# Dense expert groups with channels on partitions, routing shares read back spread over partitions, and a second group routed inside the cross attention

## What was changed

- A dense unit is now a pair of experts for all 512 tokens of the group. The gate and up weights are the stationary operand and the tokens the moving one, so the hidden values come out as [128 channels of two experts, 512 tokens], the layout which the down products take as they are. The four transposes and ScalarE's copy of each unit are gone. There are still 32 units for each dense group.
- The shares now vary along the free axis and by expert. They are transposed once for a group ([64 experts, 512 tokens]), stored to DRAM, and read back for each unit as two rows spread over 64 partitions each (256 KB a unit) into a ring of four buffers.
- Group 1 is routed in the cross attention as well as group 0. The transposes and logits of groups 2 and 3 also move there, and the first unit's gate and up products go between the attention's last steps.
- Routing, ranks and slots of the other groups move to earlier units. GpSimd applies the shares of the first 8 units, not 10. Nine blocks are combined in the rounds, not eight, and the late combinations are placed by `combine_step`. A dense group's result is added once, for 512 tokens.

```diff
-BLOCK_UNITS = 8
-GROUP_UNITS = GB * BLOCK_UNITS
-SHARED_FROM = GROUP_UNITS
+EXPERT_PAIRS = E // 2
+SHARED_FROM = EXPERT_PAIRS
 LAST_FROM = SHARED_FROM + G
-UNITS = LAST_FROM + GROUP_UNITS
+UNITS = LAST_FROM + EXPERT_PAIRS
 BEFORE_ROUNDS = LAST_FROM
-POOL_UNITS = 10
+POOL_UNITS = 8
+SHARE_SLOTS = 4
...
+    return (k >= SHARED_FROM) + min(max(0, k - SHARED_FROM), G) + (k >= UNITS)
+
+
+ROUND_COMBINES = 9
+
+
+def combine_step(n):
+
+    if n < GB * 3:
+        return LAST_FROM + n - ROUND_COMBINES
+    return min(LAST_FROM + 7 + 13 * (n - GB * 3) // 5, UNITS + 1)
...
+def shares_of(m, k):
+
+    return m.share_slots[k >= LAST_FROM][dense_before(k) % SHARE_SLOTS]
...
+        self.shares_t = Count(attention["transposed"], 3 * B)
+        self.shares_s = Count(attention["inputs_t"], 3 * B)
+        self.shares_out = Count(attention["packed"], 3 * 48 * B)
+        self.shares_in = [Count(attention[f"loaded{k}"], 40 * B) for k in range(SHARE_SLOTS)]
+
+    def wait_shares_in(self, engine, k):
+
+        d = dense_before(k)
+        wait(engine, self.shares_in[d % SHARE_SLOTS], 16 * (d // SHARE_SLOTS) + 16)
...
+            engine.wait_ge(self.unit_shares, dense_before(k) - POOL_UNITS + 1)
         else:
-            engine.wait_ge(self.unit_shares, k - POOL_UNITS + 1)
+            engine.wait_ge(self.unit_products, k + 1)
 ROUTE_STEPS = 16
+SHARES_ROUND = 2
 EARLY_ROUTES = 3
...
-            tokens, columns = m.xf[g][:, 128 * q:128 * q + 128], slice(512 * n, 512 * n + 512)
-            nc.tensor.matmul(gates, tokens, m.gate_up[:, 0, columns], start=True, stop=True)
-            nc.tensor.matmul(ups, tokens, m.gate_up[:, 1, columns], start=True, stop=True).then_inc(s.unit_in, 1)
+            g, p = place_of(k)
+            columns = slice(128 * p, 128 * p + 128)
+            nc.tensor.matmul(gates, m.gate_up[:, 0, columns], m.xf[g], start=True, stop=True)
+            nc.tensor.matmul(ups, m.gate_up[:, 1, columns], m.xf[g], start=True, stop=True).then_inc(s.unit_in, 1)
         else:
             tokens = m.xf[k - SHARED_FROM]
             nc.tensor.matmul(gates, m.shw[:, 0, :], tokens, start=True, stop=True)
             nc.tensor.matmul(ups, m.shw[:, 1, :], tokens, start=True, stop=True).then_inc(s.unit_in, 1)
-    def unit_turn(k):
-        s.wait_shared(pe, k)
-        wait(pe, s.unit_hidden, dense_before(k))
-        for p in range(4):
-            last = nc.tensor.transpose(m.bank[2][:, 128 * p:128 * p + 128], m.h[:, k % 2, 128 * p:128 * p + 128], m.ident[:])
-        last.then_inc(s.unit_t, 1)
+    def turn_shares(g):
+        misc_read()
+        pe.wait_ge(m.s.route, ROUTE_STEPS * g + ROUTE_STEPS)
+        for q in range(GB):
+            last = nc.tensor.transpose(m.misc[0:E, q * 128:q * 128 + 128], m.w[g][:, q * E:q * E + E], m.ident[:])
+        last.then_inc(s.shares_t.semaphore, 1)
+        due["shares"] += 1
     def unit_out(k):
         if is_dense(k):
-            g, q, n = place_of(k)
-            pe.wait_ge(s.unit_hidden, dense_before(k) + 1)
-            if n == 0:
-                wait(pe, s.unit_added, added_before(k))
-            for p in range(4):
+            g, p = place_of(k)
+            s.wait_shared(pe, k)
+            for q in range(GB):
                 for half in range(2):
-                    rows, e = slice(F * half, F * half + F), BLOCK_UNITS * n + 2 * p + half
+                    rows, e = slice(F * half, F * half + F), 2 * p + half
                     out = m.out_bank[half][:, 128 * q:128 * q + 128].rearrange("p (a c) -> p a c", a=2)
-                    last = nc.tensor.matmul(out, turned_hidden(m, k)[rows, 128 * p:128 * p + 128],
-                                            m.down[rows, :, F * e:F * e + F], start=n == 0 and p == 0,
-                                            stop=n == BLOCK_UNITS - 1 and p == 3)
+                    last = nc.tensor.matmul(out, m.h[rows, k % 2, 128 * q:128 * q + 128], m.down[rows, :, F * e:F * e + F],
+                                            start=p == 0 and q == 0, stop=p == EXPERT_PAIRS - 1 and q == GB - 1)
         else:
             s.wait_shared(pe, k)
             wait(pe, s.unit_added, added_before(SHARED_FROM) + max(0, k - SHARED_FROM - 1))
...
+            turn_shares(DENSE[1])
         if n == NR - 1:
             pe.wait_ge(s.tiles_s, 2 * NR)
             unit_in(BEFORE_ROUNDS)
...
             down(n)
     def tail(b, c):
-        if (b, c) == (27, 0):
+        if (b, c) == (24, 0):
             transpose_inputs(0)
-        if (b, c) == (28, 0):
+        if (b, c) == (24, 3):
             logits(0)
-        if (b, c) == (29, 2):
+        if (b, c) == (25, 2):
             transpose_inputs(1)
-        if (b, c) == (30, 2):
+        if (b, c) == (26, 2):
             logits(1)
+        if (b, c) == (29, 3):
+            turn_shares(0)
+        if (b, c) == (30, 1):
+            transpose_inputs(2)
+        if (b, c) == (30, 3):
+            logits(2)
+        if (b, c) == (31, 1):
+            transpose_inputs(3)
+        if (b, c) == (31, 3):
+            logits(3)
+
+    def gap(n):
+        if n == 0:
+            pe.wait_ge(s.weights_in, m.expert_loads)
+            unit_in(0)
...
+        if k == 11:
+            table(0)
+        if k in (14, 16):
+            transpose_inputs(6 + (k - 14) // 2)
+        if k in (15, 17):
+            logits(6 + (k - 15) // 2)
...
-    def units(first, end, begin):
-
-        if begin:
-            unit_in(first)
-            logits(2)
-            transpose_inputs(3)
+    def units(first, end):
+
         for k in range(first + 1, end + 1):
             if k < end:
                 unit_in(k)
-            if begin and k == 1:
-                logits(3)
-            if is_dense(k - 1):
-                unit_turn(k - 1)
             if first == 0:
                 routing(k - 1)
             if k > first + 1:
                 unit_out(k - 2)
     def run():
-        pe.wait_ge(s.weights_in, m.expert_loads)
-        transpose_inputs(2)
-        units(0, BEFORE_ROUNDS, True)
+        pe.wait_ge(s.tables_in, m.tables_loads)
+        ranks(1)
+        units(0, BEFORE_ROUNDS)
         tiles_in(0)
         unit_out(BEFORE_ROUNDS - 1)
         for n in range(NR):
             body(n)
         wait(pe, s.low_tiles, NR)
         wait(pe, s.high_tiles, NR)
-        units(BEFORE_ROUNDS, UNITS, False)
+        units(BEFORE_ROUNDS, UNITS)
         unit_out(UNITS - 1)
-    return tail, run
+    return tail, gap, run
...
+    def keep_shares(g):
+        wait(act, s.shares_t, DENSE.index(g) + 1)
+        nc.scalar.copy(m.turned_shares[DENSE.index(g)], m.misc[0:E, :]).then_inc(s.shares_s.semaphore, 1)
...
-    def unit_hidden(k):
-        act.wait_ge(s.unit_t, dense_before(k) + 1)
-        wait(act, s.unit_out, k - 1)
-        nc.scalar.copy(turned_hidden(m, k), m.bank[2][:]).then_inc(s.unit_hidden, 1)
...
+        if (b, c) == (30, 0):
+            keep_shares(0)
+        if (b, c) == (30, 2):
+            copy_inputs(2)
+        if (b, c) == (31, 0):
+            keep_logits(2)
+        if (b, c) == (31, 2):
+            copy_inputs(3)
     def gap(n):
         if n == 0:
-            second_scores()
-        if n == 1:
-            act.wait_ge(m.s.stats, 2 * B + 1)
-            normalise(2)
-            normalise(3)
+            keep_logits(3)
+            pair_scores(2)
...
     def run():
-        copy_inputs(2)
-        keep_logits(2)
-        copy_inputs(3)
-        keep_logits(3)
-        pair_scores(2)
         units(0, BEFORE_ROUNDS)
         for n in range(NR):
...
-        wait(dve, s.unit_out if not is_dense(k - 2) else s.unit_t, 0 if k < 2 else k - 1 if not is_dense(k - 2) else dense_before(k - 1))
+        wait(dve, s.unit_out, k - 1)
         if k == BEFORE_ROUNDS:
             dve.wait_ge(s.hidden_t, NR)
         ups = m.unit_banks[k % 2][1]
         product.then_inc(s.unit_products, 1)
         if k < POOL_UNITS:
             return
-        dve.wait_ge(s.unit_products, k + 1)
         if is_dense(k):
-            g, q, n = place_of(k)
-            dve.wait_ge(m.s.route, ROUTE_STEPS * g + ROUTE_STEPS)
-            hidden = m.h[:, k % 2, :].rearrange("p (e f) -> p e f", f=F)
-            at = E * q + BLOCK_UNITS * n
-            nc.vector.tensor_tensor(hidden, hidden, m.w[g][:, at:at + BLOCK_UNITS].unsqueeze(2).broadcast_to([128, BLOCK_UNITS, F]),
-                                    ALU.mult).then_inc(s.unit_shares, 1)
-        else:
-            nc.vector.memset(m.tmp[:, 7:8], 0.0).then_inc(s.unit_shares, 1)
+            dve.wait_ge(s.unit_products, k + 1)
+            s.wait_shares_in(dve, k)
+            nc.vector.tensor_tensor(m.h[:, k % 2, :], m.h[:, k % 2, :], shares_of(m, k), ALU.mult).then_inc(s.unit_shares, 1)
...
-    def first_scores():
-
-        dve.wait_ge(s.scores, 1)
+    def first_scores(g):
+
+        dve.wait_ge(s.scores, g + 1)
         link(nc.vector.tensor_scalar(m.sg[:], m.sg[:], 1.0, None, ALU.add))
         link(nc.vector.reciprocal(m.sg[:], m.sg[:]))
     def tail(b, c):
```

(300 more changed lines are left out.)

8 lines of the change are left out of this document (1 added, 7 removed).

## What the kernel has to compute

```python
shared = jax.nn.silu(x @ sg_w.T) * (x @ su_w.T) @ sd_w.T
logits = x @ gate_w.T
scores = jax.nn.sigmoid(logits) + gate_bias
group_scores = scores.reshape(T, G, E // G).max(axis=-1)          # E = 64 experts in G = 8 groups
_, sel_groups = lax.top_k(group_scores, TG)                       # TG = 4
...
topk_w, topk_i = lax.top_k(masked_scores, K)                      # K = 6 experts for each token
topk_w = topk_w / (topk_w.sum(axis=-1, keepdims=True) + 1e-08)
comb = jnp.zeros((T, E), x.dtype).at[jnp.arange(T)[:, None], topk_i].add(topk_w)
h = jax.nn.silu(jnp.einsum('th,eih->eti', x, eg_w)) * jnp.einsum('th,eih->eti', x, eu_w)   # i = 64
routed = jnp.einsum('eti,ehi,te->th', h, ed_w, comb)
return (shared + routed).reshape(B, S, H)
```

## Baseline

| | us |
|---|---|
| median of 3 runs | 1974.95 |
| lowest, highest | 1974.84, 1983.9 |
| the profiled execution's own time | 1978.06 |
| its span | 1976.3 |
| busy TensorE / VectorE / ScalarE / GpSimd | 1788.3 / 1354.5 / 1222.0 / 865.3 |
| mean granted clock of TensorE (1 is full speed) | 0.959 |

### Profiler output for the unedited kernel

One profiled execution on the slowest core, in us unless ns is written; L12 is line 12 of the kernel. 1 busy time (PEld: TensorE's weight loads), 2 busy tenths in 40 slices (PEclk: granted clock), 3 DMA queues, 4 the chain that ended last, 5 costly groups with the idle time before them and its releaser, 6 DMA issues.

```text
span 1976.3 us, 47055 instructions
## 1 busy us (share of the span) xinstructions
PE 1788.3 (90%) x16052; PEld 1441.5 (73%) x16113; DVE 1354.5 (69%) x3951; ACT 1222.0 (62%) x2903; POOL 865.3 (44%) x1134
## 2 busy tenths in 40 slices
PE   6999999999999999997409999999987898989998
PEld 4777778888888888885208788887764565979765
DVE  5667667777766666665897677775675767646566
ACT  4676567777777777775774666677764332656432
POOL 3555444444444444430001655532201477747674
PEclk8999999999999999999759999999998999989999
DMA  6533490000000000000003344445630012757521
GB/s 184 178 110 117 130 348 10 2 2 2 2 2 2 2 2 1 2 2 1 1 0 91 107 116 123 126 130 172 177 95 1 26 50 95 260 188 256 178 57 48
DMA packets 135925, 167.63 MB, mean 85 GB/s; under 512 B 16829, under 2 KB 112253, under 8 KB 135549
## 3 DMA queue, kind: packets, MB, share of 16 engines
q1 hardware_dynamic: 120316, 140.93, 23.3%
q0 software_dynamic: 9216, 18.89, 3.0%
q10 hardware_dynamic: 6160, 4.78, 0.7%
HBM read 82.06 MB, written 82.74 MB: 83 GB/s over the span
## 4 chain that ended last, share of the span: by engine, by line
PE 76%; DVE 10%; ACT 4%; issue 4%; SPq 2%; DMA 2%; POOL 1%; ACTq 0%; DVEq 0%; POOLq 0%
PE score_banks L285 7%; PE bank L1000 6%; PE bank L1016 6%; PE score_banks L989 5%; PE bank L941 5%; PE bank L942 4%; PE bank L943 4%; PE bank L296 4%; PE score_banks L267 4%; PE score_banks L2103 3%; PE score_banks L2073 3%; PE bank L305 2%; PE score_banks L1816 1%; PE score_banks L2121 1%; PE bank L2121 1%
## 5 line engine op out<-in xcount | busy, mean ns | idle before, releaser
L1439 POOL TENSOR_TENSOR pw<-ew,rw 128x410 f32<-128x410 f32 x256 | 222.5, 870 | 369.1 <-DVE rw L1289 369.1
L465 ACT ACTIVATE pt<-score_banks 128x512 f32<-128x512 f32 (+1 forms) x384 | 229.7, 600 | 112.6 <-PE score_banks L285 111.9
L1153 ACT ACTIVATE ew<-score_banks,nmax 128x205 f32<-128x205 f32 x512 | 217.8, 435 | 103.1 <-DVE nmax L1282 101.9
L579 DVE TENSOR_REDUCE nmx<-score_banks 128x4 fp32r<-128x512 f32 (+1 forms) x288 | 171.6, 596 | 122.1 <-PE score_banks L267 118.5
L285 PE MATMUL score_banks<-q_pack,k_diag 128*128 128x128 f32 (+1 forms) x1536 | 236.5, 277 | 0.4
L731 POOL TENSOR_SCALAR_AFFINE_SELECT pt<-pt 128x512 f32<-128x512 f32 x256 | 164.6, 644 | 165.0 <-ACT pt L465 165.0
L285 PEld LDWEIGHTS score_banks<-q_pack,k_diag 128*128 128x128 f32 (+1 forms) x1536 | 188.1, 179 | 45.8 <-issue 36.2
L267 PE MATMUL score_banks<-k_diag,q_pack 96*128 96x512 f32 (+1 forms) x384 | 187.1, 489 | 2.6 <-DMA k_diag<-k_rows 1.4
L1162 ACT COPY pwt<-bank 128x512 f32<-128x512 f32 x256 | 150.3, 587 | 46.8 <-PE bank L1000 46.8
L2698 POOL DMA_INDIRECT yk<-slots_out,idx x144 | 140.7, 977 | 71.9 <-issue 42.0
L2686 POOL DMA_INDIRECT slots_in<-xh,idx x144 | 144.0, 1000 | 58.2 <-issue 43.6
(11 more groups left out here) (448 smaller groups left out, 4638.5 us busy)
## 6 DMA issues: line engine op xcount, KB each, us to landing
slots_in<-zero SPq DMA_DIRECT2D x2, 8704.0 KB, 41.3
xr<-slots_in SPq DMA_DIRECT2D x34, 512.0 KB
slots_out<-yr SPq DMA_DIRECT2D x34, 512.0 KB, 3.2
q_rows<-q_hi SPq DMA_DIRECT2D x96, 128.0 KB, 2.7
q_pack<-q_rows SPq DMA_DIRECT2D x32, 384.0 KB
experts<-in_experts SPq DMA_DIRECT2D x25, 320.0 KB, 3.8
q_rows<-q_lo SPq DMA_DIRECT2D x48, 128.0 KB, 2.9
k_diag<-k_rows SPq DMA_DIRECT2D x64, 96.0 KB
```

The source lines that it names most:

```text
L465: nc.scalar.activation(m.pt[0:a.keys, c, :, :].rearrange("p h t -> p (h t)"), m.flip[c % 2][0:a.keys, :], ACT.Exp).then_inc(s.exped.semaph ...
L579: nc.vector.tensor_reduce(m.nmx[:, b % 2, :, 0, c], m.score[c % 2][:, 0:HC * a.columns].rearrange("p (h k) -> p h k", h=HC)[:, :, 0:a.keys ...
L1153: last = nc.scalar.activation(m.ew[:, n % 2, h, :], score_bank(m, n, h), ACT.Exp, bias=m.nmax[:, n // 2, 2 * (n % 2) + h:2 * (n % 2) + h + 1],
L1439: nc.gpsimd.tensor_tensor(m.pw[:, n, :, :], m.ew[:, n % 2, :, :], m.rw[:, n % 2, :].unsqueeze(2).broadcast_to([128, 2, KW]), ALU.mult)\
```

## Timing with the edit

The edit cost 5.8% of the run time.

The changed kernel takes 2093.42 us (median of 4 runs, 2077.52 to 2095.09) against 1974.89 us before: the ratio is 1.058, 95% interval 1.051 to 1.064. It is slower by 118.5 us between the medians, where 1931 us was predicted.

The account below looks back on a forecast made before the run. The prediction took VectorE to bound the early dense units and GpSimd's gathers the last stage; savings of 29 + 2 + 9 + 10 less 6 lost gave 44 us, so 1931 us, between 1910 and 1955.

Parts of the forecast that it names:

- The spread shares fit ahead of use in four buffers: Dense units: shares read back from DRAM, 256 KB a unit, arrive before use with four buffers.
- The case for the other side: Dense units: readback delays each of 64 by 1 us, cross attention loses 10; near 1995 us; chance of slower 0.03.
- The rounds stay: Rounds, between the early and last dense stages: their time does not change.
- A unit without transposes takes 2.7 us: Dense units: period falls from 3.44 us to an estimated 2.7 us once the transposes are gone.
- VectorE becomes the limit of the early units, near 98 us of work, 112 us in all: Early dense units: VectorE's 98 us of work in order, with some stalls, takes 112 us; saved 29.
- The shared units save 2 us: Shared units, after the early dense units: 2 us saved.
- the 31 forecast: Early dense and shared units together: 29 us and 2 us saved.
- The gap and the cross attention together save 3 us: Before the first unit: the 14 us gap shrinks to 5, saving 9; cross attention takes in moved work, losing 6.
- Late, TensorE needs 86 us and GpSimd's gathers set a floor near 107 us, saving 10: Last dense stage: 92 us of gathers plus landing, last combination and store allow no less than about 107 us; saved 10.
- The forecast of the computation: Whole kernel: 44 us saved, as 29 + 2 + 9 + 10 - 6.

## Review

### Why the prediction was wrong

The main cause of the loss: each unit's 256 KB of shares came back through a transfer whose slowest dimension is the two rows, so it ran on two of the sixteen DMA engines, at 51 GB/s, and took over 5 us where the computation of a unit needs 3.0 to 3.9 us. With the two rows read by two transfers, each spread over 64 partitions, and nothing else changed, the kernel took 1942.5 us instead of 2093.4 us. With 128 different rows in the same shape it still took 2092.5 us, so the number of readers of a row is not it. The Trainium skill states the rule in "DMA: Bandwidth & Descriptors", section "Why a DMA increments its semaphore by 16 and not by 1": the number of engines is the largest up to 16 that divides the slowest dimension (other than 1) of both access patterns. Its section "Rules for kernel authors" says that an outermost dimension smaller than 16 confines the whole transfer to at most that many engines. The traces agree: a slowest dimension of 2 gave a DMA share of 0.13, two engines of 16, and with 64 outermost the loads' queue reached 0.63.

Point by point:

- **"The spread shares fit ahead of use in four buffers": this step failed.** It gave the loads a latency of about 4 us and never asked for their rate. Four buffers hide a latency, not a rate: the loads came one each 5.5 us, so the 64 units ran at about that period, and VectorE and GpSimd waited 177 us for them. The case for the other side named the right place, readback holding each unit back, but took it for a buffer being refilled on use, at 1 us a unit beyond its old length. Units grew by 1.2 us each early (141 to 179 us for 32) and by 1.8 late (119 to 178). Its sum was off too: 64 for the units and 10 for the cross attention, less the 9 and 2 saved elsewhere, on 1975 give about 2038 us and not 1995.
- **"The rounds stay": failed for the same reason.** The rounds grew by 25 us, from 185.1 to 209.9 us between the same products. The first four share loads of the last group are issued inside the rounds, in the queue of the rounds' own loads and stores, and the next tiles landed 17 us after their issue had begun, with TensorE idle for 23.1 us. With these four loads moved behind the rounds, the rounds took 182 us.
- **A unit without transposes takes 2.7 us: somewhat too low.** With the loads spread, a late unit repeats every 3.01 us (product pairs of gate and up 1.05 and 0.86 us, the rest down products and a short wait), against 3.44 us before. The saving is the 0.44 us of the transposes, no more; the estimate had taken off 0.74, the waiting and some 0.1 more as well. For 32 units that is 96 us of TensorE and not 86.
- **VectorE becomes the limit of the early units, near 98 us of work, 112 us in all: right in part, the size too hopeful.** With the loads spread, VectorE was busy 108 of 124 us and TensorE 111, and the chain of work that ended last runs through this stage on both, some 56 us on VectorE and 66 on TensorE. So VectorE is not the limit alone. The stage saved 17 us and not 29. The forecast took work away from VectorE and left out what the change moves into this stage: VectorE's busy time rose there by 4 us (104.3 to 108.3) and fell by 4 in the shared units and by 5 in the rounds.
- **The shared units save 2 us: forecast too low.** From the first down product of the shared expert to the first product of the rounds it was 30.6 us before (1641.9 to 1672.5) and 20.5 with the loads spread (1628.6 to 1649.1), 10.1 saved. Why it is so much was not tested. Together the two stages saved 26.7 us (171.6 to 144.9), near the 31 forecast, but by luck, as two errors that mostly cancel.
- **The gap and the cross attention together save 3 us: not seen.** The first dense product starts at 1500.9 us before and at 1501.3 us in the changed kernel; in the four variants of the changed kernel, which are all alike up to there but for the first loads, it starts between 1497.5 and 1504.2 us. That spread hides a gain of this size.
- **Late, TensorE needs 86 us and GpSimd's gathers set a floor near 107 us, saving 10: near in size, not shown as the mechanism.** With the loads spread, the gathers ran without a pause from 1841.05 to 1932.23 us, 91 us against 92 before, but the stage took 104.1 us, under the floor, against 118.7 before: a saving of 14.6. The chain of work that ended last runs through the stage with over 76% of its time on TensorE and no gather in it. TensorE's 32 units at 3.01 us are 96 us, and its last product and the last gather end within about a microsecond of each other. The saving was also written too small: from 119 us to 107 it is 12, not 10.

Summed for the kernel with spread loads: 3.3 later at the start, 26.7 saved early, 3.3 lost in the rounds, 14.6 saved late, which is 34.7 us of span (1976.3 to 1941.6). The forecast of the computation was 44. So the kernel with spread loads lies inside the forecast range partly by luck, as the early dense stage saved less and the shared and late stages more. The step that failed, the rate of the loads, was worth 151 us (2093.4 - 1942.5).

The clock was lower as well: in the last dense stage TensorE's granted clock was 0.81 in the changed kernel and 0.98 with spread loads. From 1973.5 to 1974.5 us it stood at 0.50 (the lower level, 1.2 GHz), after TensorE had run nothing from 1969.8 to 1972.3 us and then one unit's down products. With the same work, TensorE's busy time in that stage was 118 us instead of 94. Since the loads set the period, this lengthening probably only filled waits; it was not measured apart.

### What to carry to other kernels

For a transfer that feeds a loop, work out the rate as well as the latency: bytes a step over the rate of the engines it really runs on. Look at the slowest dimension of the transfer: two rows spread over 64 partitions each did well here as two transfers, each with the 64 outermost. The DMA share in a stretch where only that transfer runs tells how many engines carry it. A narrow transfer also holds back what is issued behind it in the same queue, so it harms stages that do not use its data: here it cost the rounds 25 us.

### What the hardware showed that was not expected

- A transfer with a slowest dimension of 2 gave a DMA share of 0.13, two engines of 16 busy all the time, at 51 GB/s together, about 25 GB/s each, in packets of 2 KB.
- Reading two DRAM rows 64 times each or 128 different rows made no difference in such a transfer: 51 GB/s and 2093.4 or 2092.5 us.
- With narrow loads outstanding, the issue of the next transfer in the queue itself took 4.6 to 5.8 us in the rounds, also for a transfer of another kind (the rounds' own tiles, 5.8 us; before the change 0.4 us in the median and 1.5 at most).
